# Mamba stage: residue and gating moved from VectorE to ScalarE copies and Pool, next image loaded in 12 pieces

## The edit

- The next image comes in 12 pieces (8 rows each for the reordered half, then 16 rows each for the plain half), put between the transfers of C, in place of nine transfers one after the other.
- residue goes from VectorE to Pool. ScalarE now copies all 96 rows of the float32 value from PSUM to cs (32 rows before), and Pool subtracts the bf16 part from that. The helpers of Pool behind it stand one state later.
- close goes from VectorE to Pool. ScalarE copies the sum from PSUM to ysum (take_sum, a new copy), and Pool multiplies it by the gate. TensorE's next sum waits for the copy (taken), no longer for the product (closed).
- In scan, times_b and times_c the semaphore waits stand in another order, the last-coming one last.

```diff
     NGRP, GRP = 4, 2
     BR = 2 * DS
...
-            def image(x):
-                sp.dma_start(xa[lower, :], x).then_inc(x_in, 16)
-
-                for j in range(8):
-                    sp.dma_start(xa[CH + 8 * j:CH + 8 * j + 8, :],
-                                 x.rearrange("(g j) n -> j g n", j=8)[j]).then_inc(x_in, 16)
+            def piece(x, n):
+
+                if n < 8:
+                    sp.dma_start(xa[CH + 8 * n:CH + 8 * n + 8, :],
+                                 x.rearrange("(g j) n -> j g n", j=8)[n]).then_inc(x_in, 16)
+                else:
+                    own = slice(16 * (n - 8), 16 * (n - 8) + 16)
+                    sp.dma_start(xa[own, :], x[own]).then_inc(x_in, 16)
...
+                more = q == 1 and not (isinstance(b, int) and b == NB - 1)
+                if more:
...
-                        if j == NGRP + 1 and g == 0 and q == 1 and not (isinstance(b, int) and b == NB - 1):
-                            sp.wait_ge(centred, START + NQ * b + NQ)
-                            image(k["x3"][bass.ds(b + 1, 1)].rearrange("b c n -> (b c) n"))
+                        if g == 1 and more:
+                            piece(later, j - 1)
...
+                            if g == 0 and j == 1 and more:
+                                sp.wait_ge(centred, START + NQ * b + NQ)
+                            if g == 0 and j >= 1 and more:
+                                piece(later, j - 1)
+                            if g == 1 and more:
+                                piece(later, NGRP + 3 + j)
+                        if g == 1 and more:
+                            piece(later, 11)
...
-                pe.wait_ge(closed, START + G)
+                pe.wait_ge(taken, START + G)
...
-                            pe.wait_ge(resid, START + F)
+                            pe.wait_ge(high, START + F)
...
-                            pe.wait_ge(resid, START + F + 1)
+                            pe.wait_ge(high, START + F + 1)
...
+            def take_sum(G):
+
+                act.wait_ge(closed, START + G - 1)
+                act.wait_ge(yd, START + DS * G)
+                act.copy(two(ysum[:]), ps_y).then_inc(taken, 1)
...
-                act.copy(two(cs[2 * BR:3 * BR, :]), ps_f[2 * BR:3 * BR]).then_inc(high, 1)
+                act.wait_ge(resid, START + F)
+                act.copy(two(cs[:]), ps_f[0:3 * BR]).then_inc(high, 1)
...
+                            if older:
+                                take_sum(G)
...
-                        if i == 8 and ready:
+                        if i == 9 and ready:
...
-                dve.wait_ge(bready, START + V + 1)
                 if i == 0:
                     dve.wait_ge(dtud, START + G + 1)
+                dve.wait_ge(bready, START + V + 1)
...
                 V = DS * G + i
+                if not (isinstance(V, int) and V < RH):
+                    dve.wait_ge(saved, START + (DS // 2) * G + (i - RH) // 2 + 1)
+                    dve.wait_ge(hcd, START + V - RH + 1)
                 dve.wait_ge(expd, START + V + 1)
+
                 dve.wait_ge(bud, START + V + 1)
-                if not (isinstance(V, int) and V < RH):
-                    dve.wait_ge(hcd, START + V - RH + 1)
-                    dve.wait_ge(saved, START + (DS // 2) * G + (i - RH) // 2 + 1)
                 before = zcol[:] if m == 0 else state[:, g, i:i + 1]
                 dve.tensor_tensor_scan(h[:, i % RH, :], da[:, i % RH, :], ps_bu[i % 2], before,
                                        ALU.mult, ALU.add).then_inc(scand, 1)
-
-            def residue(F, g):
-                dve.wait_ge(high, START + F + 1)
-                dve.wait_ge(lowd, START + F)
-                dve.tensor_tensor(two(left[:]), ps_f[0:3 * BR], two(bc[g][:]), ALU.subtract).then_inc(resid, 1)
-
-            def close(G, R, g):
-
-                dve.wait_ge(yd, START + DS * G + DS)
-                dve.wait_ge(act_g, START + G + 1)
-                dve.wait_ge(out_p, START + R)
-                dve.tensor_tensor(two(yg[g][:]), two(gate[g][:]), ps_y, ALU.mult).then_inc(closed, 1)
...
-                            close(G - 1, Q + g - 1, 1 - g)
-                        if i == 9 and ready:
-                            residue(F, 1 - g)
                         if i == 15 and g == 1 and post:
...
+            def residue(F, g):
+                if isinstance(F, int) and F == 0:
+                    gp.wait_ge(dtud, START + 1)
+                else:
+                    gp.wait_ge(hcd, START + DS * (F - 1) + 9)
+                gp.wait_ge(midd, START + F)
+                gp.wait_ge(lowd, START + F)
+                gp.wait_ge(high, START + F + 1)
+                gp.tensor_tensor(left[:], cs[:], bc[g][:], ALU.subtract).then_inc(resid, 1)
...
-                    gp.wait_ge(hcd, START + DS * (F - 1) + 11)
+                    gp.wait_ge(hcd, START + DS * (F - 1) + 12)
...
+            def close(G, R, g):
+                gp.wait_ge(act_g, START + G + 1)
+                gp.wait_ge(out_p, START + R)
+                gp.wait_ge(taken, START + G + 1)
+                gp.tensor_tensor(yg[g][:], gate[g][:], ysum[:], ALU.mult).then_inc(closed, 1)
...
-            def times_c(G, i, after_low=None):
...
-                gp.wait_ge(scand, START + V + 1)
...
+                if after_left is not None:
+                    gp.wait_ge(resid, START + after_left)
                 if i % GRP == 0:
                     gp.wait_ge(cin[j % NGRP], START + 32 * G + 16 * (j // NGRP) + 16)
                 if not (isinstance(V, int) and V < RH):
                     gp.wait_ge(yd, START + V - RH + 1)
+
+                gp.wait_ge(scand, START + V + 1)
                 gp.tensor_tensor(hc[:, i % RH, :], h[:, i % RH, :], cc[:, i % (NGRP * GRP), :], ALU.mult)\
...
                             out_scale(Q - 1)
+                        if i == 3 and older:
+                            close(G - 1, Q + g - 1, 1 - g)
                         if i == 7 and ready:
                             correct1(F)
                         if i == 8 and ready:
+                            residue(F, 1 - g)
+                        if i == 9 and ready:
                             correct2(F)
-                        if i == 9 and ready:
+                        if i == 10 and ready:
                             step_size(F, 1 - g)
-                        if i == 10 and ready:
+                        if i == 11 and ready:
                             low_part(F, 1 - g)
-                        if i == 11 and ready:
+                        if i == 12 and ready:
                             step_product(F, 1 - g)
...
```

More of the change, by code:

```diff
@@ L1300, in stage_mamba @@
     BR = 2 * DS
-    XIN = 9 * 16
+    XIN = 12 * 16
     with ExitStack() as ctx:
@@ L1313, in stage_mamba @@
         bc = [s.sb(f"bc{i}", [3 * BR, QL], BF16) for i in range(2)]
-        cs = s.sb("cs", [P, QL])
+        cs = s.sb("cs", [3 * BR, QL])
         se, sm, sl = (s.sb(x, [P, QL]) for x in ("se", "sm", "sl"))
@@ L1318, in stage_mamba @@
         yg = [s.sb(f"yg{i}", [P, QL]) for i in range(2)]
+        ysum = s.sb("ysum", [P, QL])
         h = s.sb("h", [P, RH, QL])
@@ L1371, in stage_mamba @@
         cin = [s.sem(f"cin{i}") for i in range(NGRP)]
-        bready, bud, expd, scand, hcd, skipd, yd, saved, closed = (
-            s.sem(x) for x in ("bready", "bud", "expd", "scand", "hcd", "skipd", "yd", "saved", "closed"))
+        bready, bud, expd, scand, hcd, skipd, yd, saved, taken, closed = (
+            s.sem(x) for x in ("bready", "bud", "expd", "scand", "hcd", "skipd", "yd", "saved", "taken", "closed"))
         out_p, sq_p, ave_p, ln_p, root_p, xn_p, last_p, r_in, final = (
@@ L1463, in period @@
                 Q = NQ * b + q
+                more = q == 1 and not (isinstance(b, int) and b == NB - 1)
+                if more:
+                    later = k["x3"][bass.ds(b + 1, 1)].rearrange("b c n -> (b c) n")
                 for g in range(2):
@@ L1481, in period @@
                             store(b, q - 1)
-            image(k["x3"][0])
+            for n in range(12):
+                piece(k["x3"][0], n)
             stack(0, 0)
@@ L1884, in _ @@
             chunks(act, period)
+            take_sum(2 * NCHUNK)
             take(NCHUNK - 1)
@@ L1970, in period @@
                         times_b(G, g, i)
-                        if i == 3 and older:
-                            close(G - 1, Q + g - 1, 1 - g)
-                        if i == 9 and ready:
-                            residue(F, 1 - g)
                         if i == 15 and g == 1 and post:
                             finish(Q - 1, (m - 1) % NQ)
-            residue(0, 0)
             chunks(dve, period)
             scan(2 * NCHUNK - 1, NQ - 1, 1, DS - 1)
-            close(2 * NCHUNK - 1, NCHUNK - 1, 1)
             finish(NCHUNK - 1, NQ - 1)
@@ L2013, in low_part @@
                 if isinstance(F, int) and F == 0:
-                    gp.wait_ge(dtud, START + 1)
```

(17 more changed lines are left out.)

## The program it belongs to

```python
def _mamba(x, W_in, conv_w, conv_b, W_x, W_dt, b_dt, A_log, D_skip, W_out):
    ...
    u = jax.nn.silu((xc + conv_b[:, None]).transpose(0, 2, 1))
    x_dbl = u @ W_x.T
    dt = jax.nn.softplus(x_dbl[..., :dt_rank] @ W_dt.T + b_dt)
    Bs = x_dbl[..., dt_rank:dt_rank + D_STATE]
    Cs = x_dbl[..., dt_rank + D_STATE:]
    A = -jnp.exp(A_log)

    def step(h, inp):
        dt_t, B_t, C_t, u_t = inp
        dA = jnp.exp(dt_t[..., None] * A)
        h = dA * h + (dt_t * u_t)[..., None] * B_t[:, None, :]
        return (h, jnp.einsum('bdn,bn->bd', h, C_t))
    ...
    y = ys.transpose(1, 0, 2) + u * D_skip
    return y * jax.nn.silu(z) @ W_out.T
```

## The kernel as it stood

| | before |
|---|---|
| median of 3 runs | 6452.99 us (6450.01 to 6456.59) |
| the profiled execution's own time | 6451.64 us |
| its span | 6449.8 us |
| busy over the span: VectorE (DVE) | 5081.2 us, 79% |
| Pool | 4686.1 us, 73% |
| TensorE (PE) matmuls | 4509.5 us, 70% |
| ScalarE (ACT) | 2524.9 us, 39% |
| scans (L1937) | 1024 of 1846 ns each |
| Pool's products by C (L2035) | 1024 of 1848 ns each |

### Profiler output for the unedited kernel

The page is one execution under the profiler, slowest core; times in us unless marked ns, Lnnn a source line. Parts: engine busy times, 40 slices in busy tenths (PEclk is TensorE's granted clock), DMA queues, the critical chain, the costliest instruction groups (busy, mean ns, idle before and its releaser), DMA issues. The chain is left out here.

```text
span 6449.8 us, 55394 instructions
## 1 busy us (share of the span) xinstructions
PE 4509.5 (70%) x15006; PEld 2441.9 (38%) x15006; DVE 5081.2 (79%) x4078; ACT 2524.9 (39%) x3885; POOL 4686.1 (73%) x3364
## 2 busy tenths in 40 slices
PE   4888656565564756553257888888788887887887
PEld 2666523332323333232123433433344343443433
DVE  4888726776766677666558989989899898998998
ACT  1112111111111111110056666666666666666664
POOL 1666617777777777777457878878788787887887
PEclk8777766566565665655589999999999999999999
DMA  5556723434435344343235444444444544444443
GB/s 156 116 120 128 146 73 104 123 115 143 122 104 153 104 122 121 119 124 105 87 113 150 151 144 149 152 144 150 143 155 142 153 151 146 149 138 154 154 152 117
DMA packets 377439, 853.16 MB, mean 132 GB/s; under 512 B 194828, under 2 KB 237732, under 8 KB 372784
## 3 DMA queue, kind: packets, MB, share of 16 engines
q1 hardware_dynamic: 292432, 618.03, 32.7%
q0 software_dynamic: 84672, 231.32, 11.9%
HBM read 766.91 MB, written 56.48 MB: 128 GB/s over the span
## 5 line engine op out<-in xcount | busy, mean ns | idle before, releaser
L2035 POOL TENSOR_TENSOR ma_hc<-ma_h,ma_cc 128x784 f32<-128x784 f32 x1024 | 1885.1, 1848 | 628.5 <-DVE ma_h L1937 496.4
L827 POOL DMA_INDIRECT fl_quad<-table,fl_idx x1764 | 1698.5, 963 | 694.4 <-issue 537.0
L1592 PE MATMUL ma_bank<-ma_hc,ident 128*128 128x392 f32 x4096 | 1529.9, 495 | 74.5 <-POOL ma_hc L2035 74.5
L1937 DVE TENSOR_TENSOR_SCAN ma_h<-ma_da,ma_state,ma_bank 128x784 f32<-128x784 f32 x768 | 1417.4, 1846 | 168.6 <-POOL ma_hc L2035 67.0
L1810 ACT ACTIVATE ma_da<-ma_dt,ma_a_neg 128x784 f32<-128x784 f32 x1024 | 948.1, 943 | 496.1 <-DVE ma_h L1937 479.3
L978 DVE TENSOR_TENSOR fl_part<-fl_quad,fl_bank 128x2304 f32<-128x2304 f32 x196 | 500.3, 2552 | 709.6 <-DMA fl_quad<-table,fl_idx 697.0
L1925 DVE TENSOR_TENSOR ma_bank<-ma_dtu,ma_bank 128x784 f32<-128x784 f32 x1024 | 980.7, 958 | 32.7 <-PE ma_bank L1579 32.2
L1592 PEld LDWEIGHTS ma_bank<-ma_hc,ident 128*128 128x128 f32 x4096 | 709.0, 190 | 504.1 <-POOL ma_hc L2035 79.0
L1119 PE MATMUL fl_bank<-ident,fl_tap 128*128 128x128 f32 (+1 forms) x980 | 242.8, 410 | 935.8 <-DVE xres L996 875.0
L1579 PE MATMUL ma_bank<-ma_bc,ma_sel 96*128 96x512 bf16 (+1 forms) x2048 | 517.0, 334 | 451.4 <-DVE ma_h L1937 439.9
L986 DVE TENSOR_REDUCE fl_tap<-fl_part 128x576 f32<-128x2304 f32 x196 | 796.6, 4064 | 0.1
(11 more groups left out here) (220 smaller groups left out, 6095.8 us busy)
## 6 DMA issues: line engine op xcount, KB each, us to landing
ma_cc<-c_rows SPq DMA_DIRECT2D x512, 784.0 KB, 4.2
mx_win<-flat SPq DMA_DIRECT2D x64, 878.0 KB, 10.2
fl_quad<-table,fl_idx POOLq DMA_INDIRECT x1764, 2.7
table<-fl_xt SPq DMA_DIRECT2D x64, 392.0 KB
mx_mask<-in_c_mask SPq DMA_DIRECT2D x56, 294.0 KB, 4.4
ma_xs<-ma_x SPq DMA_DIRECT2D x64, 196.8 KB, 5.2
ma_xs<-ma_x SPq DMA_DIRECT2D x64, 196.5 KB, 5.7
mx_xf<-flat SPq DMA_DIRECT2D x8, 816.0 KB, 15.5
```

What stands on the lines that cost most here:

```text
L827: gp.indirect_dma_start(quad[i][:, kk, :], None, table, bass.IndirectOffsetOnAxis(ap=idx[i][:, kk:kk + 1], axis=0))\
L1592: ins = pe.matmul(ps_y[:, t, :], ident[:], hc[:, n % RH, at], start=False, stop=(n == DS - 1))
L1937: dve.tensor_tensor_scan(h[:, i % RH, :], da[:, i % RH, :], ps_bu[i % 2], before, ALU.mult, ALU.add).then_inc(scand, 1)
L2035: gp.tensor_tensor(hc[:, i % RH, :], h[:, i % RH, :], cc[:, i % (NGRP * GRP), :], ALU.mult)\
```

## Forecast, written ahead of the run

VectorE was taken to set the pace in the last stage, about 3,190 of 6,449.8 us. Savings of 113 + 55 + 10 - 18 = 160 us gave 6,290 us, with 6,250 to 6,345 us in 8 of 10 cases.

## Timing with the edit

The kernel now needs 2.6% less time.

| | before | after |
|---|---|---|
| median | 6452.05 us (6450.01 to 6456.59, 4 runs) | 6286.85 us (6285.64 to 6288.97, 4 runs) |
| ratio | | 0.9743, 95% interval 0.9726 to 0.976 |
| the profiled execution's own time | 6451.64 us | 6286.81 us |
| its span | 6449.8 us | 6285.0 us |

The account below looks back on a forecast made before the run.

Parts of the forecast that it names:

- 113 - 18: Last stage: 113 us saved by moving residue and gating off VectorE, less 18 us for new waits on Pool and TensorE.
- The image: Next image's load holds up C's transfers, Pool, then VectorE for 67.0 us; twelve pieces should save about 55 us.
- The two products: Residue and gating leave VectorE's path in the last stage: 0.88 us each, 1.76 us a pass, 64 passes, 113 us.
- The new waits: Pool's step-size product and TensorE's extra matmuls become nearly late for VectorE; 15 to 20 us taken back for both.
- 0.7 us of slack: Pool's product of step size and input moves one state later, leaving about 0.7 us before VectorE needs it.
- the extra matmuls near the end of a pass: TensorE's extra matmuls there get about as close to late as Pool's product; 15 to 20 us taken back for both.
- The order of the waits: Before VectorE's scans, putting the semaphore wait that counts last should save some 10 us.
- the 286 gaps of 178 ns: Scans' short gaps, 57.3 us, put down to ScalarE's decay; read as semaphore-wait cost, some 10 us of it to go.
- The strongest way to the other side: Pool falls behind and stalls VectorE over 3 us every pass, about 6,480 us; slower by over 0.2% had chance 0.04.
- the ring of four states: Pool, with five helpers and the residue in a row, might fall behind it, stalling VectorE over 3 us a pass.
- The forecast of its load: Pool gets two more products, about 3.7 us a pass: some 360 of 384 us busy, a bearable mean of 94%.

## Afterwards

### Why the prediction was right, and where its terms were not

**What decided the time.** Two causes, each shown by runs of its own. The new way to load the next image (in pieces between the transfers of C, with SyncE's wait for the centring of the present image moved behind later ones) took away 91.0 us when it was the only change, and putting the old way back into the changed kernel cost 87.2 us. The two products moved off VectorE, which sets the pace, took away 65.9 us under the old order of waits and 77.6 us under the new one. The order of waits took away 9.6 us in the changed kernel and nothing without the moved products. The prediction had 160 us and 6,290 us, the result is 165.2 us and 6286.85 us; but the sum came out because errors in its terms cancelled, and so far its closeness is luck: the image gave 36 us more than said, and the products, less the waits that they brought, 66 to 78 us for 95 (113 - 18).

**The image (said: 55 us; measured: 91.0).** That the image's transfers hold up those of C was right; the size was off. The prediction took the wait of VectorE for Pool, 67.0 us, and left some of it standing. But one stall of Pool shows up in several rows of the waits: once an image Pool waited up to 14.5 us for C, VectorE then waited for Pool ahead of the first scan of the next pass (9.28 us in the stall at 3448 us), and then for TensorE (2.23 us in the same one). TensorE had stood still behind Pool for 10.28 us, its granted clock was 0.50 from 3441.3 us on for 10.2 us, and the four matmuls of the next sum took 2.98 us for 1.48 before it could spread B. With the new way alone VectorE's wait for TensorE fell as well, from 23.5 to 6.5 us. The intervals between scans would have given it: two long ones an image, 84.6 us above the usual 2.8 us over the seven images.

A part of the stall the prediction didn't see at all. SyncE's waits before the change, 3300 to 6440 us, and its timeline ahead of that stall:

```profile
SPq L1412 <- PE ma_bank L1512: 131.8, 7, 19.6
```
```profile
3404.48 0.33 SPq L1460 DMA_DIRECT2D ma_cc<-c_rows  x1
3424.63 0.49 SPq L1412 DMA_DIRECT2D ma_xa<-x  x1
3425.21 3.69 SPq L1415 DMA_DIRECT2D ma_xa<-x  x8
3429.01 2.08 SPq L1460 DMA_DIRECT2D ma_cc<-c_rows  x2
```

Once an image SyncE waited some 19 us for TensorE to centre the present image, before it could ask for the next one, and the next pair of C stood behind that wait in its program. Pool had made room for the pair at 3410.91; it was issued at 3429.01, 18 us late. It landed at 3446.44, 17.4 us after its issue, where the median is 4.2, as nine transfers stood ahead of it in the queue. Pool had been idle since 3433.11. The change takes away both, the late issue and the nine transfers ahead, and in the kernel after no row has SyncE waiting for the centring. By an estimate from these numbers either alone would hardly have stalled Pool: behind the nine transfers but without the wait the pair would have landed at 3410.9 + 4.4 + 17.4 = 3432.7 us, and with the wait but an empty queue at 3429.0 + 4.2 = 3433.2. Neither was run, so the 91.0 us belong to both together. The Trainium skill says in "DMA: Bandwidth & Descriptors", section "Queues, rings and completion order": what SyncE issues goes to one row of rings, and each DMA engine takes its descriptors in the order of the ring. By that rule the pair waits for the nine transfers, and the trace agrees: 17.4 us for 4.2.

**The two products (said: 113 us, at 0.88 us each; measured: 0.66 us each by the intervals, 84 us).** The failed step is the price of an instruction, read as the time until the next one starts. The scan waits for the multiplication just ahead of it; where nothing lies between the two, it starts 0.09 to 0.28 us after the multiplication's end, and where residue or gating lies between, it starts with no gap, even 0.08 us before the end of the instruction ahead of it. So the product hid a gap while it stood there, and taking it out uncovers the gap. VectorE's timeline after, with no product between:

```profile
5158.48 1.85 DVE L1962 TENSOR_TENSOR_SCAN ma_h<-ma_da,ma_zcol,ma_bank 128x784 f32<-128x784 f32 x1
5160.24 0.96 DVE L1949 TENSOR_TENSOR ma_bank<-ma_dtu,ma_bank 128x784 f32<-128x784 f32 x1
5161.33 1.85 DVE L1962 TENSOR_TENSOR_SCAN ma_h<-ma_da,ma_zcol,ma_bank 128x784 f32<-128x784 f32 x1
```

The multiplication ends at 5161.20 and the scan starts 0.13 us later, while the multiplication itself, which needs nothing of the scan ahead of it, starts 0.09 us before that scan's end at 5160.33. With the gating alone put back on VectorE, multiplication and scan start 1.09 us apart without it between them and 1.74 us with it: 0.65 us. The Trainium skill, "VectorE: DVE Perf Modes", section "The DRAIN you can't avoid", reports of eight tensor_copy instructions in a row that a semaphore after each costs nothing extra. For a scan that waits for the multiplication just ahead of it the trace shows otherwise: 0.22 us lie between the two cases (0.13 + 0.09), and the measurement decides.

**The new waits (said: 15 to 20 us back, for Pool and TensorE together).** For Pool the prediction was right: 0.7 us of slack forecast for the product of step size and input, 0.5 to 1.8 us found over the passes, and VectorE never waits for Pool. For TensorE it had the right size at the wrong place. Ahead of its multiplications VectorE waits 28.7 us in the changed kernel and 10.0 us with the new image load alone (gaps too short for the rows of waits included), but not at the extra matmuls near the end of a pass, as forecast: it is the spreading of B at states 4 to 6. A stretch of VectorE's timeline with TensorE's next to it, after:

```profile
5162.90 0.51 PE L1593 MATMUL ma_bank<-ma_bc,ma_sel 96*128 96x512 bf16 x2
5163.25 1.48 PE L1600 MATMUL ma_bank<-ma_u,ma_skip_d 128*128 128x392 f32 x4
...
5163.45 0.98 DVE L1949 TENSOR_TENSOR ma_bank<-ma_dtu,ma_bank 128x784 f32<-128x784 f32 x1 [0.27 <-PE ma_bank L1593]
...
5164.56 1.48 PE L1606 MATMUL ma_bank<-ma_hc,ident 128*128 128x392 f32 x4
...
5165.88 0.50 PE L1593 MATMUL ma_bank<-ma_bc,ma_sel 96*128 96x512 bf16 x2
...
5166.41 0.98 DVE L1949 TENSOR_TENSOR ma_bank<-ma_dtu,ma_bank 128x784 f32<-128x784 f32 x1
```

TensorE spreads B, starts the next sum and adds a product to it, and the next spreading ends at 5166.38, right where VectorE starts at 5166.41. Its own work sets 2.97 us a state there, against VectorE's 2.85. It is no later than it was: with the gating alone put back on VectorE its spreading ends at the same time in the pass to 0.03 us, and VectorE, which the gating brings there 0.65 us later, finds it done. So TensorE takes 24 to 28 us of the 42 that moving the gating should bring (24 by VectorE's idle time, 28 by the median intervals), and that kernel took 6304.43 us, only 17.6 us more. The part of the chain that runs over Pool and ScalarE is small: with ScalarE's shift one state later the kernel took 6282.18 us. Another 3.3 us went at the end of the kernel, where copy and Pool's product stand in place of one product of VectorE: 22.7 us from the last scan's start to the end, 19.4 before.

**The order of the waits (said: 10 us; measured: 9.6 us, or none).** The short gaps were the order's: with the old order in the changed kernel they were back and it took 6296.44 us. But the 286 gaps of 178 ns did not go with the new order, as the prediction had it. They became 134 ns, and the gaps of 91 ns between them rose to 134 as well, which is the same sum; the rows of waits are gone because gaps that short are not listed there. What the order saves stands at the first two states of a pass, 285 and 260 ns before and 134 after, and at state 3 where no product covers it. By the gaps that is 24 us with the products on VectorE and 29 us without, where TensorE took back 14. With the products still on VectorE the order brought nothing (6364.46 us for 6362.38): VectorE then waited 0.86 us for TensorE at state 5 of most second passes, as TensorE's granted clock stood at 0.50 for 3.4 us in 25 of these 32 passes, for 9 of 32 under the old order. Of the 77.6 us that the moved products are worth under the new order some 22 are this low clock (estimate, by the intervals of the passes with and without it).

**The strongest way to the other side,** Pool falling behind the ring of four states, didn't come: Pool is busy for 370.77 of 400 us, and no row has VectorE waiting for it. The forecast of its load, some 360 of 384 us or 94%, doesn't follow from its own terms: 320.92 us and 3.7 us for each of 8.1 passes are 351 us, 91%. Measured are 93%.

### What to carry to other kernels

Price a stall by the intervals between the pacing engine's instructions and not by one row of the waits: the engines behind the stalled one have to catch up too, and their rows are part of it. Price an instruction to be taken away by the start-to-start time with and without it between the same neighbours: an independent instruction between a producer and its reader hides the gap between them. And when the pacing engine gets faster, see at every place which other engine is ready just in time; here TensorE took 24 to 28 of the 42 us of one product, and, with the products still on VectorE, all of the gain from a better order of waits. When a transfer comes late, look at the issuing engine too: here the pair of C was issued 18 us after its place was free, behind a wait that had nothing to do with it.

### What the runs showed of the hardware

- A scan of VectorE that waits for the multiplication just ahead of it starts 134 ns after its end with one order of the semaphore waits in front of it, and 178 and 91 ns by turns with another (285 and 260 ns at a pass's first two states); an instruction that waits for nothing late starts about 84 ns before the end recorded for the one ahead.
- Waits put down to ScalarE's decay in some 290 gaps of 0.18 us were not ScalarE's: with another order of the waits these gaps were 134 ns, while ScalarE's decays kept their 943 ns each.
- TensorE's granted clock was 0.50 for 112.6 us of the stage before, for 34.1 us with the new image load alone, for 99.0 us with the order of waits added to it, and for 23.9 us after. At each of the seven stalls before, in which TensorE stood idle for 9 to 11 us, it was 0.50 for 10.2 or 13.7 us. The matmuls of the sum over the states took 496 ns on the mean before and 495 after (5000 to 5400 us).
